# Scatter and attention of a graph kernel: one VectorE operand in PSUM, and VectorE adds the destination's row to the gathered list

## The edit

In `scatter_pairs`, the broadcast operands (`keys_p`, `weights_p`, `new`, `left_p`, `tile_row`) lie in PSUM, so that each long operation with two inputs reads one of them from PSUM; small copies fill them. In `attend`, the logits `lg`, the attention vector `arow_p` and the destination's right row `own_p` lie in PSUM. TensorE no longer adds this row to the gathered list and ScalarE no longer copies that part: VectorE adds it, straight from `gathered` to `at_z`. ScalarE writes the exponentials twice (to `at_z` and to `lg`). The destination's row moves from the last place to the one behind the picked rows, and the logits are formed in two parts. `own_free` is now given behind VectorE's addition, and GpSimd waits for it behind the tile's gathers, ahead of the own rows for two tiles later.

```diff
-        new = s.sb("new", [P, 2, S])
+        beside = bank(g, 7)
+        keys_p, weights_p = beside[:, 0:S], beside[:, S:2 * S]
+        new = beside[:, 2 * S:4 * S].rearrange("p (c k) -> p c k", c=2)
+        left_p, tile_row = beside[:, 4 * S:4 * S + LW], beside[:, 4 * S + LW:4 * S + LW + LS]
...
+                ln.mark(dve.tensor_copy(left_p, key[:, bass.ds(t, 1), :].squeeze(1)))
                 ln.after(dve.tensor_tensor(same[:, :, :], free_bcast(high[:, bass.ds(t, 1), :].squeeze(1), LS, 0),
-                                           free_bcast(tile_row[:, :], 0, LW), ALU.is_equal))
-                ln.after(dve.tensor_tensor(masked[:, :, :], same[:, :, :], free_bcast(left[:, :], LS, 0), ALU.mult))
+                                           free_bcast(tile_row, 0, LW), ALU.is_equal))
+                ln.after(dve.tensor_tensor(masked[:, :, :], same[:, :, :], free_bcast(left_p, LS, 0), ALU.mult))
...
+                    st.after(dve.tensor_copy(keys_p, a[:, 0, :]))
+                    dve.sem_inc(g["v_turns"], 1)
...
+                        sq.mark(dve.tensor_copy(weights_p, b[:, 1, :]))
                         dve.wait_ge(differs_free, n + 1)
-                        sq.after(dve.tensor_tensor(differs[:, :, :], free_bcast(a[:, 0, :], 0, S),
+                        sq.after(dve.tensor_tensor(differs[:, :, :], free_bcast(keys_p, 0, S),
...
-                                                          in1=free_bcast(b[:, 1, :], S, 0), op0=ALU.mult, op1=ALU.add))
+                                                          in1=free_bcast(weights_p, S, 0), op0=ALU.mult, op1=ALU.add))
...
-NS = LS + LB + 1
+NZ = LS + 1
+NS = NZ + LB
...
-        lg = s.sb("lg", [P, NS, heads])
+        beside = g["banks"][:, 6:8, :].rearrange("p a n -> p (a n)")
+        lg = beside[:, 0:NS * heads].rearrange("p (k h) -> p k h", h=heads)
+        own_p = beside[:, NS * heads + hc:NS * heads + hc + wd]
+        arow_p = beside[:, NS * heads:NS * heads + hc]
...
-            pool.wait_ge(nid_in[0], 16)
-            own_rows(0)
+            for b in range(2):
+                pool.wait_ge(nid_in[b], 16)
+                own_rows(b)
 
             def tile(t, b, i, last):
                 halves = list_halves(pool, g, t)
-                if not last:
-                    wait_count(pool, nid_in[1 - b], 16 * (i + 1 + b), g["pool_turns"])
-                    wait_count(pool, own_free, t + 1, g["pool_turns"])
-                    own_rows(1 - b)
...
                 pool.reg_mov(prev, extra_of(pool, g, t))
+                if not last:
+                    wait_count(pool, nid_in[b], 16 * (i + 2), g["pool_turns"])
+                    wait_count(pool, own_free, t + 1, g["pool_turns"])
+                    own_rows(b)
...
-            def add_gathered(t, b, i):
-
-                pe.reg_add(gathered[b], gathered[b], list_halves(pe, g, t) * (LH * 16))
-                wait_count(pe, g_in[b], pe.snap(gathered[b], min_val=1, max_val=T * LB * 16), g["pe_turns"])
-                wait_count(pe, blank[b], i * (2 * (LB // LH - 1)) + 2 * (LB // LH - 1), g["pe_turns"])
-                pe.sem_inc(gi_free[b], 1)
-                for k in range(nl):
-                    wait_count(pe, z_copied, t * (ng + nl) + ng + k + 1, g["pe_turns"])
-                    out = bank(g, k % ZB)[:, 0:gw * wd]
-                    own_first(out, b)
-                    mm = pe.matmul(out, g["ident"][:, :], G[:, b, k * gw:(k + 1) * gw, :].rearrange("p k w -> p (k w)"),
-                                   start=False, stop=True, skip_group_check=True)
-                    mm.then_inc(z_ready, 1)
...
-                    add_gathered(t + 1, 1 - b, i + b)
...
-            dve.sem_inc(own_free, 1)
...
-                zb, rows = z[:, b], own[:, b]
-                wait_count(dve, z_copied, t * (ng + nl) + ng + ZB, g["v_turns"])
-                st.mark(dve.scalar_tensor_tensor(out=zt[:, 0:LS, :], in0=zb[:, 0:LS, 0:hc], scalar=0.0,
-                                                 in1=free_bcast(arow[:, :], LS, 0), op0=ALU.max, op1=ALU.mult))
+                zb, Gb, rows = z[:, b], G[:, b], own[:, b]
+
+                def logits(some, lo, hi):
+                    st.after(dve.scalar_tensor_tensor(out=zt[:, lo:hi, :], in0=some[:, :, 0:hc], scalar=0.0,
+                                                      in1=free_bcast(arow_p, hi - lo, 0), op0=ALU.max, op1=ALU.mult))
+                    st.after(dve.tensor_reduce(lg[:, lo:hi, :], by_head(zt[:, lo:hi, :]), AX.X, ALU.add))
+                    st.after(dve.tensor_tensor(lg[:, lo:hi, :], lg[:, lo:hi, :], some[:, :, hc:wd], ALU.add))
+
                 if last:
                     wait_count(dve, own_in[b], i * 16 + 16, g["v_turns"])
                 st.mark(dve.tensor_copy(own_kept[:, b, :], rows[:, 1, :]))
-                st.mark(dve.tensor_tensor(zb[:, NS - 1, :], rows[:, 0, :], rows[:, 1, :], ALU.add))
-                st.wait()
+                st.mark(dve.tensor_copy(own_p, rows[:, 1, :]))
+                wait_count(dve, z_copied, t * ng + ng + ZB, g["v_turns"])
+                st.after(dve.tensor_tensor(zb[:, LS, :], rows[:, 0, :], rows[:, 1, :], ALU.add))
+                logits(zb[:, 0:NZ], 0, NZ)
+                lack = lacks[:, bass.ds(t, 1), :].squeeze(1) if not isinstance(t, int) else lacks[:, t, :]
+                st.mark(dve.tensor_tensor(lg[:, 0:LS, :], lg[:, 0:LS, :], free_bcast(lack, 0, heads), ALU.add))
+                dve.reg_add(gathered[b], gathered[b], halves * (LH * 16))
+                wait_count(dve, g_in[b], dve.snap(gathered[b], min_val=1, max_val=T * LB * 16), g["v_turns"])
+                wait_count(dve, blank[b], i * (2 * (LB // LH - 1)) + 2 * (LB // LH - 1), g["v_turns"])
+                dve.sem_inc(gi_free[b], 1)
+                st.after(dve.tensor_tensor(zb[:, NZ:NS, :], Gb, free_bcast(own_p, LB, 0), ALU.add))
+                dve.sem_inc(g_free[b], 1)
                 dve.sem_inc(own_free, 1)
-                wait_count(dve, z_copied, t * (ng + nl) + ng + nl + ZB, g["v_turns"])
-                dve.sem_inc(g_free[b], 1)
-                st.after(dve.scalar_tensor_tensor(out=zt[:, LS:NS, :], in0=zb[:, LS:NS, 0:hc], scalar=0.0,
-                                                  in1=free_bcast(arow[:, :], NS - LS, 0), op0=ALU.max, op1=ALU.mult))
-                st.after(dve.tensor_reduce(lg[:, :, :], by_head(zt[:, :, :]), AX.X, ALU.add))
-                st.after(dve.tensor_tensor(lg[:, :, :], lg[:, :, :], zb[:, :, hc:wd], ALU.add))
-                lack = lacks[:, bass.ds(t, 1), :].squeeze(1) if not isinstance(t, int) else lacks[:, t, :]
-                st.after(dve.tensor_tensor(lg[:, 0:LS, :], lg[:, 0:LS, :], free_bcast(lack, 0, heads), ALU.add))
-                st.after(dve.tensor_reduce(tops[:, b, :], lg[:, :, :].rearrange("p k h -> p h k"), AX.X, ALU.max))
-                st.after(dve.tensor_tensor(lg[:, :, :], lg[:, :, :], free_bcast(tops[:, b, :], NS, 0), ALU.subtract))
+                logits(zb[:, NZ:NS], NZ, NS)
+                st.after(dve.tensor_reduce(tops[:, b, :], lg.rearrange("p k h -> p h k"), AX.X, ALU.max))
+                st.after(dve.tensor_tensor(lg, lg, free_bcast(tops[:, b, :], NS, 0), ALU.subtract))
                 dve.sem_inc(ex_ready, 1)
...
-                wait_count(dve, ex_done, t + 1, g["v_turns"])
-                st.mark(dve.tensor_tensor(by_head(zb[:, 0:LS, :]), by_head(zb[:, 0:LS, :]),
-                                          free_bcast(zb[:, 0:LS, hc:wd], 0, chans), ALU.mult))
-                st.after(dve.tensor_tensor(by_head(zb[:, LS:NS, :]), by_head(zb[:, LS:NS, :]),
-                                           free_bcast(zb[:, LS:NS, hc:wd], 0, chans), ALU.mult))
+                wait_count(dve, ex_done, 2 * t + 2, g["v_turns"])
+                st.mark(dve.tensor_tensor(by_head(zb[:, 0:NZ, :]), by_head(zb[:, 0:NZ, :]),
+                                          free_bcast(lg[:, 0:NZ, :], 0, chans), ALU.mult))
+                st.after(dve.tensor_tensor(by_head(zb[:, NZ:NS, :]), by_head(zb[:, NZ:NS, :]), free_bcast(lg[:, NZ:NS, :], 0, chans),
+                                           ALU.mult))
                 dve.sem_inc(wgt_ready, 1)
...
-                act.activation(z[:, b, :, hc:wd], lg[:, :, :], ACT.Exp).then_inc(ex_done, 1)
+                act.activation(z[:, b, :, hc:wd], lg, ACT.Exp).then_inc(ex_done, 1)
+                act.activation(lg, lg, ACT.Exp).then_inc(ex_done, 1)
```

More of the change, by code:

```diff
@@ L580, in scatter_pairs @@
         first_out, rest_out = s.sem("first_out"), s.sem("rest_out")
-        tile_row = s.sb("tile_row", [P, LS])
         left = s.sb("lane_left", [P, LW])
@@ L603, in scatter_pairs @@
         block = ctx.enter_context(nc.Block())
-        T_STEPS, U_STEPS, Q_STEPS = 1, 13, 11
-        LANE_STEPS = 8 + 2 * (LW // 8)
+        T_STEPS, U_STEPS, Q_STEPS = 1, 14, 12
+        LANE_STEPS = 9 + 2 * (LW // 8)
         code_groups = -(-T // 4)
@@ L715, in _ @@
             ln = Steps(dve, lane_steps)
```

(40 more changed lines are left out.)

## The computation

```python
def _gatv2_conv(x, src, dst, Wl, bl, Wr, br, att, bias, Hh, Cc):   # (12 heads, 12 chans), then (1, 64)
    s, d = _add_self_loops(src, dst)
    xl = (x @ Wl + bl).reshape(N, Hh, Cc)
    xr = (x @ Wr + br).reshape(N, Hh, Cc)
    e = jax.nn.leaky_relu(xl[s] + xr[d], NEG_SLOPE)
    logits = jnp.einsum('ehc,hc->eh', e, att)
    m = jax.ops.segment_max(logits, d, num_segments=N)
    a = jnp.exp(logits - m[d])
    denom = jax.ops.segment_sum(a, d, num_segments=N)
    a = a / (denom[d] + 1e-16)
    out = jax.ops.segment_sum(xl[s] * a[:, :, None], d, num_segments=N)
    return out.reshape(N, Hh * Cc) + bias
...
    # third layer: softmax of the edge weights over source and over destination
    incoming_norm = _segment_softmax(edge_attrs, to_, n)
    outgoing_norm = _segment_softmax(edge_attrs, from_, n)
```

## The kernel as it stood

| quantity | value |
|---|---|
| time, median of 3 runs | 6391.77 us (6391.4 to 6391.79) |
| profiled execution, its own time | 6387.43 us |
| profiled execution, span | 6385.3 us |
| busy: PE / PEld / DVE / ACT / POOL | 2251.2 / 1733.9 / 2946.7 / 965.2 / 3477.2 us |
| first gather of `attend` with 12 heads | at 2249.50 us |
| first indirect DMA of the stage behind it | at 3482.21 us, after 68.27 us in which POOL idled |
| `attend` with one head: first own row, last fill of the list | 3596.15 us, 4464.65 us |

### Profiler output for the unedited kernel

The page is one execution under the profiler, slowest core; times in us unless marked ns, Lnnn a source line. Parts: engine busy times, 40 slices in busy tenths (PEclk is TensorE's granted clock), DMA queues, the critical chain, the costliest instruction groups (busy, mean ns, idle before and its releaser), DMA issues. The chain is left out here.

```text
span 6385.3 us, 82908 instructions
## 1 busy us (share of the span) xinstructions
PE 2251.2 (35%) x19219; PEld 1733.9 (27%) x19220; DVE 2946.7 (46%) x4993; ACT 965.2 (15%) x1397; POOL 3477.2 (54%) x3335
## 2 busy tenths in 40 slices
PE   2001212210000646777786456677496300000001
PEld 1001112110000424655565245556482100000000
DVE  9315677764534545756675233444344322222221
ACT  0201112210058011221221101111004100000000
POOL 0365777677720057657553367766100277777774
PEclk9999999999955668988898577888698755555555
DMA  9320000000068433222221233322309432222221
GB/s 412 116 30 11 5 5 6 6 4 3 5 212 307 165 64 65 61 57 59 55 55 31 48 38 46 49 47 46 136 2 367 166 50 51 54 53 53 49 50 35
DMA packets 360018, 490.75 MB, mean 77 GB/s; under 512 B 242303, under 2 KB 266112, under 8 KB 359936
## 3 DMA queue, kind: packets, MB, share of 16 engines
q0 software_dynamic: 118064, 135.36, 13.1%
q1 hardware_dynamic: 225072, 271.66, 12.7%
q10 hardware_dynamic: 16800, 82.74, 3.1%
HBM read 367.05 MB, written 122.44 MB: 77 GB/s over the span
## 5 line engine op out<-in xcount | busy, mean ns | idle before, releaser
L1717 POOL DMA_INDIRECT gathered<-TAB,gat_idx x1000 | 1190.1, 1190 | 319.0 <-issue 302.2
L874 POOL DMA_INDIRECT PAIR<-pair,pair_at x876 | 963.3, 1100 | 339.5 <-issue 339.2
L2214 POOL DMA_INDIRECT e_rows<-FEATURES,e_idx x876 | 840.9, 960 | 274.7 <-issue 266.3
L1744 PE MATMUL banks<-own_thirds,ident_b 128*128 128x468 bf16 (+1 forms) x1800 | 483.7, 381 | 572.6 <-DMA gathered<-TAB,gat_idx 506.6
L1795 PEld LDWEIGHTS banks<-at_z,ident 128*128 128x128 f32 x4900 | 616.6, 194 | 37.5 <-issue 30.9
L1795 PE MATMUL banks<-at_z,ident 128*128 128x156 f32 (+1 forms) x4900 | 617.0, 289 | 20.8 <-DVEq L1921 20.8
L2322 DVE TENSOR_TENSOR e_z<-e_rows,e_attr 128x512 f32 x116 | 80.3, 692 | 928.2 <-DMA e_rows<-FEATURES,e_idx 849.1
L802 PE MATMUL banks<-differs,ident_b 128*128 128x32 bf16 (+6 forms) x3642 | 191.9, 221 | 843.6 <-DVEq L746 843.6
L1937 ACT COPY at_z<-banks 128x468 f32<-128x468 f32 (+1 forms) x600 | 309.5, 528 | 1131.6 <-PE banks L1756 822.2
L2393 PE MATMUL banks<-ident,oxt 128*64 128x128 f32 x25 | 6.7, 419 | 1324.2 <-ACT oxt L2381 1324.2
L802 PEld LDWEIGHTS banks<-differs,ident_b 128*128 128x128 bf16 x3642 | 183.5, 119 | 849.2 <-issue 849.2
(11 more groups left out here) (408 smaller groups left out, 4530.5 us busy)
## 6 DMA issues: line engine op xcount, KB each, us to landing
PAIR<-fill ACTq DMA_DIRECT2D x25, 3200.0 KB, 34.7
rows<-PAIR SPq DMA_DIRECT2D x100, 800.0 KB
prow<-PAIR SPq DMA_DIRECT2D x25, 3200.0 KB
at_codes<-CODES SPq DMA_DIRECT2D x50, 768.0 KB
KEPT<-A SPq DMA_DIRECT2D x25, 800.0 KB, 14.6
A<-KEPT SPq DMA_DIRECT2D x25, 800.0 KB, 22.1
gathered<-TAB,gat_idx POOLq DMA_INDIRECT x1000
PAIR<-pair,pair_at POOLq DMA_INDIRECT x876
```

What stands on the lines that cost most here:

```text
L874: pool.indirect_dma_start(g["PAIR"], at, pair[:, k, c, :], None, bounds_check=OFF - 1, oob_is_err=False).then_inc(rest_out if j else first ...
L1717: pool.indirect_dma_start(G[:, b, c, :], None, left, at).then_inc(g_in[b], 16)
L1744: pe.matmul(out, g["ident_b"][:, :], row, start=(third == 0), stop=False, skip_group_check=True)
L2214: pool.indirect_dma_start(G[:, k, c, :], None, table, at).then_inc(g_in[q], 16)
```

## On the chip

New time over old: 0.9708, so faster.

The changed kernel takes 6205.33 us, median of 4 runs (6201.04 to 6209.37), against 6391.78 us (6391.4 to 6393.22). The ratio is 0.9708, with a 95% interval of 0.9691 to 0.9725: 186 us less. The profiled execution took 6204.75 us.

What follows compares the result with a forecast made beforehand. GpSimd's indirect DMAs, with what waits for them, were taken to pace the two stages. Gains of 140 us (12 heads), 45 us (one head) and 50 us (scatter) sum to 235 us: 6157 us, between 6070 and 6270 us.

Steps and rivals of the forecast that it cites:

- sum of 235 us: Whole kernel: gains of 140 us with 12 heads, 45 us with one head and 50 us in scatter.
- VectorE's long operations would not get shorter: Both stages: a PSUM operand ends most holding up of GpSimd's DMAs, but VectorE's long operations don't get shorter themselves.
- Attention with 12 heads: Attention, 12 heads: 11.6 us of waiting less 3.9, 0.6 and 1.4 wins 5.7 us a tile, about 140 us.
- The time of a tile with up to 24 gathers in series with their landing and the addition: Attention, 12 heads: gathers of 30 us, a guessed landing of 4 us and the addition, some 39 us a tile.
- Attention with one head: Attention, one head: GpSimd is the pace; the gain is 1.8 us a tile, 45 us in all.
- 4.8 us of holding up: Attention, one head: about 20 x 0.24 us a tile of holding up, of which 3 us are given back.
- Scatter: Scatter: VectorE waits only 146.9 us for GpSimd, and extra copies cost some 30 us; gain taken as 50 us.
- the 131 us that GpSimd was thought to be able to win: Scatter: 876 scatters at a mean of 1.10 us lie 131 us in all over 0.95 us each.
- The extra copies: Scatter: where VectorE itself is the pace, its extra copies cost some 30 us.
- The strongest way to a slower kernel: Attention: PSUM doesn't free GpSimd, serial gathers stay held up, 50 x 3 = 150 us, 6540 us; chance of slower 0.05.

## Review

### Why the prediction was right, and which terms were off

The main cause of the 186 us is that GpSimd's indirect DMAs are no longer held up while VectorE works: the mean of a gather fell from 1190 to 969 ns, that of a scatter from 1100 to 987. Before, such a DMA took 4.50 us when it started under a VectorE operation with two inputs in SBUF; with one of the inputs in PSUM it takes 0.95 us under an operation of the same length. The changed kernel with nothing but these operands moved back to SBUF took 6468.78 us in place of 6205.33, with VectorE busy for as long (3138.5 and 3131.3 us), and the kernel before with nothing but the PSUM operands took 6202.29 us. The prediction named this mechanism, the direction, and 6157 us in a range of 6070 to 6270. Its sum of 235 us was too large by 53 in the profiled executions: 9 with 12 heads, 26 with one head, 7 in scatter, and 10 in the rest of the kernel, for which it had no term.

The Trainium skill (SBUF — State Buffer, section "Who interferes with whom") says that a VectorE instruction with two SBUF inputs contends with a GpSimd instruction that reads SBUF, and one with at most one SBUF input outside the two-port modes does not. The traces agree in both halves: an indirect DMA took 3.92 us under a two-input operation with both inputs in SBUF, and 0.95 us under a reduction and under a two-input operation that reads PSUM. The same section infers that making a DMA's descriptors escapes a `tensor_tensor`, because it needs only the write side. For these indirect DMAs, which take their row numbers from SBUF, the measurement says otherwise.

That VectorE's long operations would not get shorter held: the operation on 3600 elements took 3.91 us before and 3.90 us after.

Attention with 12 heads was put at 140 us and won 131.1. The reasoning was that 11.6 us of waiting a tile would shrink to 1.4, less 3.9 us for the addition and 0.6 us for copies. VectorE's busy time in this stage rose from 776.6 to 888.0 us, 4.5 us a tile, as the last two terms say (the addition takes 4.05 us), and its wait for the gathered rows came to 25.4 us in 25 tiles (1.0 us each). VectorE's other idle time grew by 22 us, for which there was no term. The time of a tile with up to 24 gathers in series with their landing and the addition had been estimated at 39 us. With 24 gathers it was 41.62 us (from the addition at 2552.90 us to the one at 2594.52): the DMA for the own rows, 0.94 us, also stands in this chain and had been left out. With 20 gathers VectorE's own work is the pace, at 38.87 us.

Attention with one head was put at 45 us and won 18.9. The reasoning was 4.8 us of holding up won per tile, less 3 us because each list now starts behind the addition of the one before. Both terms were off, the first by more: its 4.8 us were taken from the gathers' mean over both passes (1.19 us, against 0.95). Taken apart, the passes differ. The groups of GpSimd in the kernel before, in the stretch of the 12-head pass and then in that of the one-head pass, and the DMA for the own rows in the one-head pass after:

```profile
L1717 POOL DMA_INDIRECT gathered<-TAB,gat_idx x500 | 650.6, 1301 | 166.7 <-issue 152.4 <-DMA gat_idx<-AIDX 14.3
```

```profile
L1717 POOL DMA_INDIRECT gathered<-TAB,gat_idx x500 | 539.4, 1079 | 152.3 <-issue 149.8 <-DMA nidc<-nid_i 1.8 <-DMA x_idx<-AIDX 0.3
...
L1692 POOL DMA_INDIRECT own<-TAB,nidc x25 | 23.7, 947 | 164.1 <-DMA at_lacks<-LACKS 83.0 <-DVEq L1899 73.9 <-issue 7.1
```

```profile
L1702 POOL DMA_INDIRECT own<-TAB,nidc x26 | 24.7, 948 | 217.3 <-DVEq L1903 125.7 <-DMA at_lacks<-LACKS 82.8 <-issue 8.8
```

With 12 heads, where VectorE's operations last up to 3.9 us, a gather took 1301 ns; with one head, where they last 1.8 us, 1079 ns. Against 965 ns after the change that is 20 x 0.114 = 2.3 us a tile, not 4.8. What was given back is GpSimd's wait for `own_free`, which grew from 73.9 to 125.7 us, 2.1 us a tile and not 3. The two nearly cancel: from the start of the first gather to the end of the last the pass got only 5.0 us shorter (864.8 to 859.8 us). The other 13.8 us lie behind the last gather (58.3 us before, 44.5 after), where VectorE in the kernel before still had the tile before the last to weigh; the sum had no term for them, so that this stage won anything worth naming is in part luck. With `own_free` given ahead of VectorE's wait for the gathered list in the changed kernel the stage fell from 1021.0 to 933.8 us, 3.5 us a tile: more than the 2.1, since this wait then fell to 29.6 us, below the 73.9 of the kernel before.

Scatter was put at 50 us and won 42.7: of the 131 us that GpSimd was thought to be able to win, most could not be used. The 131 had been counted over 0.95 us, but a scatter that nothing holds up takes 0.98 us (the median, before and after); GpSimd's busy time with scatters fell by 98.7 us (963.3 to 864.6). VectorE's wait for GpSimd fell from 146.9 to 92.7 us, and GpSimd's own idle time ahead of its scatters rose from 339.5 to 395.8 us: it now waits longer for VectorE. The scatter at 1081.73 us, for example, starts after 13.38 us of idling, 1.4 us behind VectorE's last write of `pair`; in the kernel before no such pause but the first was longer than 7.61 us. The extra copies were put at 30 us; with them, but with all operands in SBUF, scatter took 1279.6 us against 1265.7 before, so they cost about 14 us. The freed GpSimd gives 1279.6 - 1223.0 = 56.6 us.

The strongest way to a slower kernel, 6540 us, was that PSUM would not free GpSimd while the lists lay in series, at 3 us a tile. The changed kernel with the operands back in SBUF is just that case. It took 6468.78 us, 80 us more than the kernel before in the same series of runs (6388.76 us): 14 us in scatter, for its copies, and 68 us in the two attention stages, 1.4 us a tile. So VectorE's addition and the new order cost some 68 us as long as the operands lay in SBUF (with the second exponential and the copies), gained nothing beside the PSUM operands (6205.33 against 6202.29 us with these alone), and gained 118 us beside them once `own_free` was given early (6083.78 us). The prediction had not asked what each half of the change is worth by itself.

All else took 10.3 us longer after the change (2857.3 against 2847.0 us). It was 9.7 us longer with the PSUM operands alone, and 1.0 us with the operands in SBUF. Of the 10.3 us 8.1 lie behind attention, in code that the change did not touch, and single executions of the changed kernel already differ by 8.3 us; the cause was not followed and stays open.

### What to carry to other kernels

Where GpSimd issues indirect DMAs beside VectorE, look at the durations of single ones in the timeline: those that stretch to the end of a two-input VectorE operation tell what one input in PSUM would free, even though VectorE itself gets no faster. Cost it stage by stage, because the stretch depends on the length of the operation that covers it (1301 against 1079 ns here), and it is won only where GpSimd is the pace. When an engine's wait for a semaphore is moved, ask what else is queued behind it: here a wait for a small buffer, moved behind a later step of its consumer, put two double-buffered lists in series and cost 122 us.

### What the runs showed of the hardware that was not expected

An indirect DMA held up by a two-input operation ends about 0.8 us behind it and not at a later gap: in the kernel with the operands in SBUF one started at 2781.45 us, the operation over it ended at 2784.56 us, the DMA at 2785.37 us, though the next two-input operation had begun at 2784.47 us. In the kernel before the DMA that started at 3023.72 us ended 0.82 us behind the operation over it.

The maximum over 49 rows for 12 heads reads 588 elements with a step of 12. It took 1183 ns from SBUF before the change, 770 ns from PSUM after it, and 1167 ns in the changed kernel with the operands back in SBUF. The plain subtraction on the same 588 elements takes 771 ns in SBUF and 778 ns in PSUM. The Trainium skill (SBUF — State Buffer, its note on cachelines) says that in SBUF a step beyond a line of 16 bytes is paid for; the 1183 and 1167 ns agree. It gives PSUM shorter lines still, of 8 bytes, and there this VectorE read paid nothing.
